# GpSimd makes the high half of the second normalisation by a cast of the normalised value, in place of a second activation on ScalarE

## The chip, the cores and the metric

The kernel runs on one core of a Trainium2 chip. The metric is the device time in microseconds (us) of one execution. In the profile the engines are PE (TensorE's matmuls) and PEld (its weight loads), DVE (VectorE), ACT (ScalarE), POOL (GpSimd) and SP (SyncE, which only issues transfers here). L492 is line 492 of the kernel before.

## What is computed

The input is 64 sequences of 256 frames with 192 features. Three layers follow one another, with residual sums:

```python
h = _L0_tok_ref(x, ...)                        # tanh scores, softmax over windows of 4 frames (stride 2),
                                               # weighted sum, projection: 127 rows of 192 per sequence
h = h + _L0_attn_ref(_layernorm(h), ...)       # 12 heads over a shared latent of rank 64
h = h + _L0_ffn_ref(_layernorm(h), ...)        # gated mixture: 8 experts (2 of them used per row) and a shared one

def _layernorm(x, axis=-1, eps=1e-05):
    m = jnp.mean(x, axis=axis, keepdims=True)
    v = jnp.var(x, axis=axis, keepdims=True)
    return (x - m) / jnp.sqrt(v + eps)
```

The change concerns the second `_layernorm`, the one in front of the mixture of experts.

## The kernel before

The 127 rows of a sequence lie on the partitions, its 192 features along the free axis. All 64 sequences stay in one tile `res` in SBUF. Most products are made in two f16 halves: a value is split into a high half, rounded to f16, and a low half, which is the rest. TensorE then multiplies halves.

The program is written by hand, one instruction stream for each engine, and semaphores join them. A first part, the walk, is a loop of 78 steps (`it` = 0 to 77) in which each engine works on many sequences at once, each at another stage: in step `it` POOL weighs the windows of sequence `it - 5`, makes the first normalisation of `it - 8` and finishes the second of `it - 13`. The order inside a step is the order of the calls in each engine's function `step`. An engine runs its stream in order and stands still at a wait. After the walk the experts run over 16 groups of four sequences, from about 560 us on.

In a step POOL makes, in this order: the low half of the second normalisation (L492); the variance of two sequences at once, its power -1/2 and the first shift (L437, L449, L456); the high and low half of the first normalisation (L472, L478) from xn1, which ScalarE makes in between (L590); a copy of the latent (L485); the weighing of windows (L405); the second shift (L463); two sums (L415, L424). In steps 21 to 49 it ends with one instruction that makes the high half of a piece of the experts' weights (L524 for w2, L529 for w3 and w1). VectorE makes the low halves of these weights (L875 and others) in steps 23 to 47.

The second normalisation before: ScalarE computes it twice from `res`, with scale `rstd` and bias `shift`. `second_hi` (L675) writes it into the first 192 columns of `z2` as f16, and after three copies of the latent (L609, L614, L621) `second_norm` (L666) writes it into `xn2` as f32. In the next step POOL's `second_lo` (L492) writes `xn2 - z2` high into the other half of `z2`. TensorE then transposes `z2`, three pieces of 128 columns, for the gate and the experts (L1192). `second_lo` waits for both results of ScalarE, and `z2` and `xn2` have two buffers each.

On the other engines these matter: VectorE's statistics (L1009 and, for the mean and variance, L1017, on which POOL's variance waits); VectorE's split of the row maxima (L971, L978), whose result TensorE transposes (L1272) near the start of its step; ScalarE's copies of the query halves (L629) and its exponentials (L649).

Of the kernel before, what the change touches and what calls it, by code (L numbers as in the profile page):

```python
# [39 lines left out]
ACT = mybir.ActivationFunctionType  # L40
AX = mybir.AxisListType

B, S, D = 64, 256, 192
# [19 lines left out]
LAG = 4  # L63
# [18 lines left out]
def on(n):  # L82

    return 0 <= n < B


def upto(n):

    return min(n, B - 1) + 1
# [13 lines left out]
def audio_tower(nc, x, x_t, w_tok, b_tok, v_tok, vb_tok, p_tok, attn_w, attn_vb, core, head_res,  # L103
                gate_w, gate_b, w1, w3, w2, eye, out):
    with ExitStack() as ctx:
        def sb(name, shape, dt=F32):
            return ctx.enter_context(nc.sbuf_tensor(name, shape, dt))
# [4 lines left out]
        def sem(name):  # L112
            return ctx.enter_context(nc.semaphore(name))
# [61 lines left out]
        res = sb("res", [P, B, D])  # L175
        stats = sb("stats", [P, 2, 6])
        mv = sb("mv", [P, 2, 2, 2])
        shift = sb("shift", [P, 2, 2])
        rstd = sb("rstd", [P, 2, 2])
        vpe = sb("vpe", [P, 2])  # L180
        xn1 = sb("xn1", [P, 2, D])
        xn2 = sb("xn2", [P, 2, D])
        z1 = sb("z1", [P, 2, 2 * D], F16)
        z2 = sb("z2", [P, 2, 2 * D], F16)
# [41 lines left out]
        for name, width in sizes:  # L226
# [12 lines left out]
        s = {n: sem(n) for n in (  # L239

            "tok_params", "attn_params", "head_params", "w1_params", "w3_params", "w2_params",
            "amax_part", "amaxT_psum", "amax_diag", "amax_psum", "ffn_amax", "ffn_rows", "ffn_top", "ffn_all", "prep", "consts", "tok_ready", "attn_ready", "heads_ready", "ffn_scaled",
            "ffn_hi", "ffn_lo", "zd_in0", "zd_in1", "zd_in2",

            "xT_in0", "xT_in1", "wins_in0", "wins_in1", "shifted0", "shifted1",
            "max_rows0", "max_rows1", "max_rows2", "spread0", "spread1", "spread2",

# [142 lines left out]
        def _(pool):  # L390
# [36 lines left out]
            def both(n):  # L427

                return 0 <= n < B + LAG

            def variance(n):

                if both(n):
                    pool.wait_ge(s["mv1"], upto(n))
                    if n >= LAG:
                        pool.wait_ge(s["mv2"], n - LAG + 1)
                    pool.tensor_tensor(vpe[:], mv[:, n % 2, :, 1], eps[0:P, :].to_broadcast([P, 2]),  # L437
                                       ALU.add).then_inc(s["vpe_done"], 1)

            def power_of(n):  # L440

                if both(n):
                    pool.wait_ge(s["vpe_done"], n + 1)
                    if n >= 2:
                        pool.wait_ge(s["xn1"], upto(n - 2))
                    if n >= LAG + 2:
                        pool.wait_ge(s["z2_hi"], n - LAG - 1)
                        pool.wait_ge(s["xn2"], n - LAG - 1)
                    pool.tensor_tensor(rstd[:, n % 2, :], vpe[:], minus_half[0:P, :].to_broadcast([P, 2]),  # L449
                                       ALU.pow).then_inc(s["rstd_done"], 1)  # L450

            def first_shift(n):

                if on(n):
                    pool.wait_ge(s["rstd_done"], n + 1)
                    pool.tensor_scalar(shift[:, n % 2, 0:1], mv[:, n % 2, 0, 0:1], rstd[:, n % 2, 0:1], -1.0,  # L456
                                       ALU.mult, ALU.mult).then_inc(s["shift1"], 1)
# [8 lines left out]
            def first_hi(n):  # L466

                if on(n):
                    pool.wait_ge(s["xn1"], n + 1)
                    if n >= 2:  # L470
                        pool.wait_ge(s["z1T_psum"], n - 1)
                    pool.tensor_copy(z1[:, n % 2, 0:D], xn1[:, n % 2, :]).then_inc(s["z1_hi"], 1)  # L472

            def first_lo(n):

                if on(n):
                    pool.wait_ge(s["z1_hi"], n + 1)
                    pool.tensor_tensor(z1[:, n % 2, D:2 * D], xn1[:, n % 2, :], z1[:, n % 2, 0:D],  # L478
                                       ALU.subtract).then_inc(s["z1_done"], 1)

            def latent_copy(n):

                if on(n):
                    pool.wait_ge(s["lat_hi"], n + 1)
                    pool.tensor_copy(lat_b[0:R, n % RING, :], lat_a[0:R, n % RING, :]).then_inc(s["lat_copied"], 1)  # L485

            def second_lo(n):

                if on(n):
                    pool.wait_ge(s["xn2"], n + 1)  # L490
                    pool.wait_ge(s["z2_hi"], n + 1)
                    pool.tensor_tensor(z2[:, n % 2, D:2 * D], xn2[:, n % 2, :], z2[:, n % 2, 0:D],  # L492
                                       ALU.subtract).then_inc(s["z2_done"], 1)
# [10 lines left out]
                                       ALU.subtract).then_inc(s["inner_lo_done"], 1)  # L504

            def step(it):
                second_lo(it - 13)
                variance(it - 8)
                power_of(it - 8)
                first_shift(it - 8)  # L510
                first_hi(it - 8)
                first_lo(it - 8)
                latent_copy(it - 9)
                weigh(it - 5)
                second_shift(it - 8)
                halve(it - 5)
                pool_up(it - 5)

                if it in HI_SPLITS:
                    name, m = HI_SPLITS[it]  # L520
                    pool.wait_ge(s["ffn_scaled"], 1)
                    if name == "w2":
                        part = slice(2 * m, min(2 * m + 2, NE))
                        pool.tensor_scalar(w2_hi[:, part, :], w2_raw[:, part, :], inverse[:, W2:W2 + 1], None,  # L524
                                           ALU.mult).then_inc(s["ffn_hi"], 1)
                    else:
                        (c, raw, hi, lo), tile = ffn[name], m // 4
                        cols = slice(m % 4 * FW // 12, (m % 4 + 1) * FW // 12)
                        pool.tensor_scalar(hi[:, tile, cols], raw[:, tile, cols], inverse[:, c:c + 1], None,  # L529
                                           ALU.mult).then_inc(s["ffn_hi"], 1)  # L530

                if it == B + 12:
                    inner_los(0, 0)
# [16 lines left out]
        def _(act):  # L550
# [109 lines left out]
            def second_norm(n):  # L660

                if on(n):
                    act.wait_ge(s["shift2"], n + 1)
                    if n >= 2:
                        act.wait_ge(s["z2_done"], n - 1)
                    act.activation(xn2[:, n % 2, :], res[:, n, :], ACT.Identity, bias=shift[:, (n + LAG) % 2, 1:2],  # L666
                                   scale=rstd[:, (n + LAG) % 2, 1:2]).then_inc(s["xn2"], 1)

            def second_hi(n):

                if on(n):
                    act.wait_ge(s["shift2"], n + 1)
                    if n >= 2:
                        act.wait_ge(s["z2T_psum"], n - 1)
                    act.activation(z2[:, n % 2, 0:D], res[:, n, :], ACT.Identity, bias=shift[:, (n + LAG) % 2, 1:2],  # L675
                                   scale=rstd[:, (n + LAG) % 2, 1:2]).then_inc(s["z2_hi"], 1)

            def copy_z2T(n):

                if on(n):  # L680
# [26 lines left out]
            def step(it):  # L707
                copy_ctxT(it - 11)
                query_hi(2, it - 9)
                copy_z1T(it - 8)  # L710
                exps(0, it - 10)
                second_hi(it - 12)
                latent_low_rows(it - 8)
                latent_high_rows(it - 8)
                latent_again(it - 8)
                second_norm(it - 12)
                exps(1, it - 10)
                copy_h(it - 6)
                query_hi(0, it - 8)
                copy_maxT(it - 9)  # L720
                exps(2, it - 10)
                first_norm(it - 7)
                window_exp(it - 3)
                query_hi(1, it - 8)
                tanh(it - 1)
                copy_pooledT(it - 5)
                copy_z2T(it - 13)

                part = LOADS.get(it)
                if part == "w2":  # L730
                    act.dma_start(w2_raw, w2).then_inc(s["w2_params"], 16)
                elif part == "w3":
                    act.dma_start(w3_raw, w3.rearrange("p (a n) -> p a n", a=3)).then_inc(s["w3_params"], 16)
                elif part == "w1":
                    act.dma_start(w1_raw, w1.rearrange("p (a n) -> p a n", a=3)).then_inc(s["w1_params"], 16)
                if it == B + 11:
                    silus(0, 0)
                if it == B + 12:
                    inner_his(0, 0)
                    silus(1, 1)  # L740
                if it == B + 13:
                    inner_his(1, 1)
# [809 lines left out]
```

## Time and profile before

| | before |
|---|---|
| median of 3 runs | 1027.72 us (1022.72 to 1033.29) |
| profiled execution | 1025.71 us, its span 1023.9 us |
| granted TensorE clock, mean | 0.994 |
| PE busy | 966.0 us (94%), 8611 instructions |
| DVE busy | 807.9 us (79%), 2576 instructions |
| ACT busy | 692.7 us (68%), 1715 instructions |
| POOL busy | 618.7 us (60%), 1057 instructions |

The shares are means over two very different parts. In the walk all four engines are busy most of the time; in the expert part TensorE is, and the others follow it. A wait in the trace is put down to the instruction that released it. "Idle" in a row is the time that the engine stood still in front of that instruction. A matmul's end is modelled, so TensorE's own rows are read by their starts and by the waits between them. In the chain of waits, "issue" is time in which the engine waited for nothing that the trace shows.

### The profile page before, as it was taken

The page shows a single profiled execution, that of the slowest core. Times are in us where ns is not written, and L with a number is a line of the kernel's source. Part 1 is how long each engine was busy: PE and PEld are TensorE (multiplying, and loading weights), DVE is VectorE, ACT ScalarE, POOL GpSimd, SP SyncE. Part 2 cuts the span into 40 slices and gives each one's busy share as a digit, 9 for nine tenths or more (in the row PEclk, how much of TensorE's full clock was granted, in tenths as well). Part 3 has the DMA queues.
Part 4 walks back from the last instruction along what each step waited for, and adds up shares of the span by engine and source line. Part 5 has one row for each costly group of instructions (what it writes and reads, how often), then busy time and mean ns, then how long its engine had stood idle before and what let it go on. Part 6 is the DMA issues. An engine that isn't in the chain of part 4 may idle for free.

```text
span 1023.9 us, 27302 instructions
## 1 busy us (share of the span) xinstructions
PE 966.0 (94%) x8611; PEld 690.7 (67%) x8611; DVE 807.9 (79%) x2576; ACT 692.7 (68%) x1715; POOL 618.7 (60%) x1057
## 2 busy tenths in 40 slices
PE   4599999999999999999998899999999999999997
PEld 3578877778877888888775455656555556556564
DVE  4499888899889988888886598777776777777776
ACT  1279988899989999999997534454444444444543
POOL 3477778888888888777863434444444444444443
PEclk9999999999999999999999899999999999999999
DMA  6556555555555556656533000000000000000001
GB/s 199 183 146 159 149 147 146 144 152 153 149 144 147 146 145 164 153 148 163 142 88 79 14 19 11 20 18 20 18 19 20 19 18 20 19 20 19 19 17 32
DMA packets 82956, 91.81 MB, mean 90 GB/s; under 512 B 28319, under 2 KB 73983, under 8 KB 82559
## 3 DMA queue, kind: packets, MB, share of 16 engines
q1 hardware_dynamic: 82383, 85.64, 32.4%
q10 hardware_dynamic: 432, 4.42, 1.1%
q8 instruction: 72, 1.18, 0.5%
q14 instruction: 69, 0.57, 0.2%
HBM read 43.79 MB, written 6.24 MB: 49 GB/s over the span
## 4 chain that ended last, share of the span: by engine, by line
PE 60%; DVE 17%; issue 8%; POOL 5%; ACT 4%; DMA 3%; SPq 3%; POOLq 0%; DVEq 0%; ACTq 0%
PE tok_b L1181 12%; PE s_bank L1181 9%; PE pool_b L1181 8%; PE max_b L1181 6%; PE lat_b_ L1181 6%; PE q_bank L1181 5%; PE ctx_b L1181 4%; PE turn_b L1181 4%; PE ctx_b L1338 3%; DVE row_max L961 2%; DVE res L1044 2%; DMA q_b<-max_hlT 2%; DVE stats L1009 2%; SPq L300 1%; DMA score<-score 1%
## 5 line engine op out<-in xcount | busy, mean ns | idle before, releaser
L503 POOL TENSOR_TENSOR q_b<-q_b,q_a 128x254 f16<-128x254 f32 x288 | 187.0, 670 | 259.4 <-ACT q_a L704 259.3
L704 ACT ACTIVATE q_a<-q_b 128x254 f16<-128x254 f32 x288 | 115.7, 415 | 111.5 <-DVE q_b L1032 111.5
L961 DVE TENSOR_REDUCE row_max<-max_b 127x4 f32<-127x508 f32 x192 | 131.4, 684 | 35.1 <-PE max_b L1181 33.2
L1181 PE MATMUL tok_b<-w_tok_s,xT 96*128 96x192 f32 (+1 forms) x512 | 121.4, 364 | 21.3 <-DVE score L885 14.3
L649 ACT ACTIVATE stage<-s_bank,exp_scale 127x508 f32<-127x508 f32 x192 | 131.7, 686 | 13.9 <-PE s_bank L1181 12.9
L1032 DVE SCALAR_TENSOR_TENSOR q_b<-lat_b_,inner_scale,q_a 128x254 f32<-128x254 f32 x144 | 62.7, 477 | 90.2 <-ACT q_a L693 90.0
L693 ACT ACTIVATE q_a<-tok_b,power 128x508 f32<-128x508 f32 x72 | 49.2, 683 | 108.6 <-PE tok_b L1181 108.6
L1181 PEld LDWEIGHTS tok_b<-w_tok_s,xT 96*128 96x128 f32 (+1 forms) x512 | 89.0, 206 | 24.4 <-issue 16.9
L405 POOL TENSOR_TENSOR wins<-wins,win_e 127x768 f32<-127x768 f32 x64 | 93.4, 1460 | 19.4 <-issue 11.9
L954 DVE TENSOR_TENSOR q_lows<-q_bank,q_pair 128x254 f16<-128x254 f32 x192 | 79.3, 413 | 4.7 <-ACT q_pair L629 2.1
L629 ACT ACTIVATE q_pair<-q_bank 128x254 f16<-128x254 f32 x192 | 72.5, 378 | 10.2 <-PE q_bank L1181 8.4
L1181 PE MATMUL s_bank<-q_a,lat_a 128*127 128x508 f16 x192 | 74.3, 387 | 4.8 <-DMA q_b<-max_hlT 4.3
L1181 PE MATMUL max_b<-lat_d,q_pair 128*127 128x254 f16 x384 | 76.7, 281 | 1.8 <-ACT q_pair L629 0.9
L1032 DVE SCALAR_TENSOR_TENSOR q_b<-s_bank,inner_scale,q_a 128x254 f32<-128x254 f32 x144 | 62.7, 477 | 17.1 <-PE s_bank L1181 16.7
L1181 PE MATMUL s_bank<-q_b,lat_b 128*127 128x508 f16 x192 | 72.6, 378 | 0.0
L1181 PE MATMUL q_bank<-lat_a,head_hi 128*128 128x127 f16 x384 | 64.2, 220 | 4.6 <-DVE lat_a L935 2.7
L415 POOL TENSOR_TENSOR half<-wins 127x384 f32<-127x384 f32 x64 | 63.6, 994 | 0.6
L1181 PE MATMUL q_bank<-lat_a,head_lo 128*128 128x127 f16 x384 | 63.7, 219 | 0.0
L1181 PE MATMUL tok_b<-z2T,w_hi 128*128 128x508 f16 x216 | 59.8, 385 | 0.0
L1181 PE MATMUL s_bank<-z2T,w_hi 128*128 128x508 f16 x216 | 59.0, 381 | 0.0
L1181 PE MATMUL pool_b<-z2T,w_hi 128*128 128x508 f16 x216 | 58.5, 378 | 0.0
L1181 PE MATMUL lat_b_<-z2T,w_hi 128*128 128x508 f16 x216 | 58.3, 378 | 0.0
(198 smaller groups left out, 3046.8 us busy)
## 6 DMA issues: line engine op xcount, KB each, us to landing
wins<-in_x SPq DMA_DIRECT2D x64, 384.0 KB, 3.3
q_a<-q_pair SPq DMA_DIRECT2D x256, 95.2 KB, 2.2
xT<-in_x_t SPq DMA_DIRECT2D x64, 192.0 KB, 3.7
q_b<-q_lows SPq DMA_DIRECT2D x128, 95.2 KB, 2.2
out<-res SPq DMA_DIRECT2D x15, 336.0 KB, 2.6
z2T<-in_w ACTq DMA_DIRECT2D x2, 1728.0 KB, 7.5
q_pair<-z2T SPq DMA_DIRECT2D x32, 63.5 KB, 2.4
score<-score SPq DMA_DIRECT2D x64, 1.0 KB
```

What stands on the lines that cost most here:

```text
L405: pool.tensor_tensor(wins[0:P, n % 2, :, :], wins[0:P, n % 2, :, :], win_e[:, n % 2, :].unsqueeze(2).to_broadcast([P, PL, D]), ALU.mult).t ...
L415: pool.tensor_tensor(half[:], wins[0:P, n % 2, 0:2, :], wins[0:P, n % 2, 2:4, :], ALU.add).then_inc(s["half_done"], 1)
L503: pool.tensor_tensor(inner_lo[:, half_, part], inner[:, half_, part], inner_hi[:, half_, part], ALU.subtract).then_inc(s["inner_lo_done"], 1)
L629: act.activation(q_pair[:, n % 2, u * 2 * P:(u + 1) * 2 * P], q_bank[:, 0:2 * P], ACT.Copy).then_inc(s["q_hi"], 1)
L649: act.activation(probs[:, (NU * n + u) % 4, :], s_bank[0:P, 0:UW], ACT.Exp, scale=exp_scale[0:P, :]).then_inc(s["exp_done"], 1)
L693: act.activation(silu[:, half_, :], banks[half_][:, 0:TB * P], ACT.Silu, scale=power[:, W1:W1 + 1]).then_inc(s["silu_done"], 1)
L704: act.activation(inner_hi[:, half_, part], inner[:, half_, part], ACT.Copy).then_inc(s["inner_hi_done"], 1)
L954: dve.tensor_tensor(q_lows[:, n % 2, cols], q_bank[:, 0:2 * P], q_pair[:, n % 2, cols], ALU.subtract).then_inc(s["q_lo"], 1)
L961: dve.tensor_reduce(row_max[:, n % 2, :].rearrange("p (a q) -> p q a", a=2)[:, 2 * u:2 * u + 2, :], max_bank[0:P, 0:UW].rearrange("p (q a ...
L1032: dve.scalar_tensor_tensor(inner[:, half_, part], banks[2 + half_][:, part], inner_scale[:], silu[:, half_, part], ALU.mult, ALU.mult).the ...
L1181: return pe.matmul(out_, lhsT, rhs, start=start, stop=stop)
L1338: last = pe.matmul(ctx_bank[32 * h:32 * h + HV, u * P:(u + 1) * P], vals[:, n % 2, u * U + h, :], probs[:, (NU * n + u) % 4, h * P:(h + 1) ...
```

## The change

ScalarE's `second_hi` is removed, and `second_norm` takes its place in ScalarE's step, ahead of the three copies of the latent. POOL gets a `second_hi` of its own at the start of its step, just ahead of `second_lo`: a cast of `xn2` to f16 into `z2`. It waits for `xn2` and for the transposes that read the same buffer of `z2` two sequences earlier. `second_lo` then waits for the cast alone, and `power_of` for `xn2` alone.

```diff
             def power_of(n):
...
                     if n >= LAG + 2:
-                        pool.wait_ge(s["z2_hi"], n - LAG - 1)
                         pool.wait_ge(s["xn2"], n - LAG - 1)
...
+            def second_hi(n):
+
+                if on(n):
+                    pool.wait_ge(s["xn2"], n + 1)
+                    if n >= 2:
+                        pool.wait_ge(s["z2T_psum"], n - 1)
+                    pool.tensor_copy(z2[:, n % 2, 0:D], xn2[:, n % 2, :]).then_inc(s["z2_hi"], 1)
+
             def second_lo(n):
 
                 if on(n):
-                    pool.wait_ge(s["xn2"], n + 1)
                     pool.wait_ge(s["z2_hi"], n + 1)
...
             def step(it):
+                second_hi(it - 13)
                 second_lo(it - 13)
...
-            def second_hi(n):
-
-                if on(n):
-                    act.wait_ge(s["shift2"], n + 1)
-                    if n >= 2:
-                        act.wait_ge(s["z2T_psum"], n - 1)
-                    act.activation(z2[:, n % 2, 0:D], res[:, n, :], ACT.Identity, bias=shift[:, (n + LAG) % 2, 1:2],
-                                   scale=rstd[:, (n + LAG) % 2, 1:2]).then_inc(s["z2_hi"], 1)
-
...
                 exps(0, it - 10)
-                second_hi(it - 12)
+                second_norm(it - 12)
                 latent_low_rows(it - 8)
                 latent_high_rows(it - 8)
                 latent_again(it - 8)
-                second_norm(it - 12)
                 exps(1, it - 10)
```

On POOL, around the boundary of two steps in the part with weight splits, the rows before are these (operation, output and inputs, shape, and the semaphores waited for; `z` stands for z1 and z2, `xn` for xn1 and xn2):

```order
L424 TENSOR_TENSOR pooled<-half 127x192 [waits pooledT_psum,half_done]
L529 TENSOR_SCALAR w_hi<-z2T,inverse 128x288 [waits ffn_scaled]
L492 TENSOR_TENSOR z<-xn,z 127x192 [waits z2_hi,xn2]
L437 TENSOR_TENSOR vpe<-mv,eps 127x2 [waits mv2,mv1]
L449 TENSOR_TENSOR rstd<-vpe,minus_half 127x2 [waits z2_hi,xn2,xn1,vpe_done]
L456 TENSOR_SCALAR shift<-mv,rstd 127x1 [waits rstd_done]
```

And at the same place with the change, with the changed file's line numbers:

```order
L424 TENSOR_TENSOR pooled<-half 127x192 [waits pooledT_psum,half_done]
L536 TENSOR_SCALAR w_hi<-z2T,inverse 128x288 [waits ffn_scaled]
L492 CAST z<-xn 127x192 [waits z2T_psum,xn2]
L498 TENSOR_TENSOR z<-xn,z 127x192 [waits z2_hi]
L437 TENSOR_TENSOR vpe<-mv,eps 127x2 [waits mv2,mv1]
L448 TENSOR_TENSOR rstd<-vpe,minus_half 127x2 [waits xn2,xn1,vpe_done]
L455 TENSOR_SCALAR shift<-mv,rstd 127x1 [waits rstd_done]
```

A cast now stands between the step's last instruction and the subtract, and the subtract waits for the cast. On ScalarE, from the first exponential of a step to the second, the rows before are:

```order
L649 ACTIVATE stage<-s_bank,exp_scale 127x508 [waits ctx_psum,s_psum]
L675 ACTIVATE z<-res,shift,rstd 127x192 [waits z2T_psum,shift2]
L609 ACTIVATE lat_d<-lat_b_ 64x127 [waits max_psum,lat_psum]
L614 ACTIVATE lat_d<-lat_b_ 64x127
L621 ACTIVATE lat_a<-lat_b_ 64x127 [waits s_psum]
L666 ACTIVATE xn<-res,shift,rstd 127x192 [waits z2_done,shift2]
```

And with the change, again with its own line numbers:

```order
L656 ACTIVATE stage<-s_bank,exp_scale 127x508 [waits ctx_psum,s_psum]
L673 ACTIVATE xn<-res,shift,rstd 127x192 [waits z2_done,shift2]
L616 ACTIVATE lat_d<-lat_b_ 64x127 [waits max_psum,lat_psum]
L621 ACTIVATE lat_d<-lat_b_ 64x127
L628 ACTIVATE lat_a<-lat_b_ 64x127 [waits s_psum]
```

One of the two activations over `res` is gone, and the other stands ahead of the copies. The streams of PE, DVE and SP are the same in both.

## Rows read from the trace of the kernel before

**Rows 1.** Stretches: length; busy PE, PEld, DVE, ACT, POOL; granted clock, DMA share, GB/s.
```profile
79.87:153.07 73.20, 69.58 (x764) 58.93 (x762) 64.48 (x238) 67.16 (x181) 55.70 (x101) 1.00 0.59 150
153.07:380.51 227.44, 220.92 (x2384) 181.09 (x2383) 203.52 (x725) 206.78 (x560) 198.44 (x337) 1.00 0.57 148
380.51:532.31 151.80, 148.07 (x1663) 125.04 (x1661) 131.75 (x477) 144.51 (x394) 118.00 (x219) 1.00 0.57 145
...
600.00:1024.00 424.00, 415.30 (x2978) 245.55 (x2976) 313.20 (x845) 200.97 (x407) 176.07 (x272) 1.00 0.07 19
```

**Rows 2.** POOL's groups, 153.07 to 380.51: busy us, mean ns, idle before, releaser.
```profile
L424 POOL TENSOR_TENSOR pooled<-half 127x192 f32<-127x192 f32 x28 | 19.1, 680 | 2.2
...
L472 POOL CAST z<-xn 127x192 f16<-127x192 f32 x28 | 9.6, 343 | 18.1 <-ACT xn L590 18.1
...
L437 POOL TENSOR_TENSOR vpe<-mv,eps 127x2 f32<-127x2 f32 x28 | 5.4, 192 | 1.3 <-DVE mv L1017 1.3
```

**Rows 3.** POOL in order of time, one step: start, length, operation, idle before.
```profile
324.16 0.54 POOL L492 TENSOR_TENSOR z<-xn,z 127x192 f16<-127x192 f32 x1
324.66 0.18 POOL L437 TENSOR_TENSOR vpe<-mv,eps 127x2 f32<-127x2 f32 x1
...
326.66 0.34 POOL L472 CAST z<-xn 127x192 f16<-127x192 f32 x1 [0.65 <-ACT xn L590]
327.09 0.55 POOL L478 TENSOR_TENSOR z<-xn,z 127x192 f16<-127x192 f32 x1
...
331.24 1.00 POOL L529 TENSOR_SCALAR w_hi<-z2T,inverse 128x288 f16<-128x288 f32 x1
332.23 0.54 POOL L492 TENSOR_TENSOR z<-xn,z 127x192 f16<-127x192 f32 x1
```

**Rows 4.** ScalarE's groups in the same stretch.
```profile
L675 ACT ACTIVATE z<-res,shift,rstd 127x192 f16<-127x192 f32 x28 | 15.8, 563 | 0.0
L590 ACT ACTIVATE xn<-res,shift,rstd 127x192 f32<-127x192 f32 x28 | 15.3, 547 | 9.7 <-POOL shift L456 9.1
```

**Rows 5.** POOL in order of time, a step without weight splits.
```profile
410.29 0.55 POOL L492 TENSOR_TENSOR z<-xn,z 127x192 f16<-127x192 f32 x1 [0.21 <-ACT xn L666]
411.11 0.19 POOL L437 TENSOR_TENSOR vpe<-mv,eps 127x2 f32<-127x2 f32 x1 [0.26 <-DVE mv L1017]
...
417.00 0.60 POOL L424 TENSOR_TENSOR pooled<-half 127x192 f32<-127x192 f32 x1
417.81 0.55 POOL L492 TENSOR_TENSOR z<-xn,z 127x192 f16<-127x192 f32 x1 [0.21 <-ACT xn L666]
```

**Rows 6.** TensorE's waits, 380.51 to 525.13: us in total, times, longest.
```profile
PE s_bank L1181 <- DMA q_b<-max_hlT: 1.4, 3, 0.7
PE lat_b_ L1272 <- DVE max_hl L978: 1.3, 3, 0.5
```

**Rows 7.** POOL in order of time, at two places.
```profile
249.65 1.01 POOL L529 TENSOR_SCALAR w_hi<-z2T,inverse 128x288 f16<-128x288 f32 x1
...
307.72 0.54 POOL L492 TENSOR_TENSOR z<-xn,z 127x192 f16<-127x192 f32 x1
```

**Rows 8.** VectorE's L978 in order of time, at three places.
```profile
250.02 0.15 DVE L978 SCALAR_TENSOR_TENSOR max_hl<-row_max,max_hl 127x12 f16<-127x12 f32 x1
...
307.83 0.45 DVE L978 SCALAR_TENSOR_TENSOR max_hl<-row_max,max_hl 127x12 f16<-127x12 f32 x1
...
410.42 0.45 DVE L978 SCALAR_TENSOR_TENSOR max_hl<-row_max,max_hl 127x12 f16<-127x12 f32 x1
```

**Rows 9.** Chain of waits, 525 to 605: start, us, what.
```profile
532.55 0.34 DVE max_hl L978
...
539.73 0.07 DVE max_hl L978
...
546.99 0.34 DVE max_hl L978
...
567.50 0.43 issue
```

## The prediction

> **What bounds the kernel now.** I read the table of stretches first, then who waits for whom in each, then single steps. The attention walk is a loop of 78 steps; POOL's step begins where L492, the low half of the second normalisation, starts, and I cut the stretches there [rows 1]. The reader should see that after 600 us TensorE is busy 415.3 of 424.0 us and the expert part runs at its own pace; the edit touches nothing there. Steps 22 to 49 (153.07 to 380.51 us, 28 steps, 8.12 us each) end with one weight-splitting instruction on POOL (L524 or L529). I call them loaded. Steps 50 to 69 (380.51 to 532.31, 20 steps, 7.59 each) have none, and I call them plain.
>
> In the loaded steps POOL is busy 198.4 of 227.4 us [rows 1], and the groups show what the rest is: 18.1 us in front of L472 for ScalarE's first normalisation L590, once in each of 28 steps, 1.3 us in front of L437 for VectorE's statistics, and hand-overs from one POOL instruction to the next [rows 2]. The 18.1 us is no slack: L590 itself waits for POOL, 9.1 us in all for POOL's shift [rows 4], so shift, L590 and L472 are one round trip of 0.65 us within POOL's own sequence. One step shows it: from L492 at 324.16 to L492 at 332.23 the instructions follow without a gap but the 0.65 [rows 3]. POOL with that round trip is a closed loop and sets 8.07 us there.
>
> In the plain steps POOL waits 0.21 us for ScalarE's xn2 in front of L492 and 0.26 us for VectorE in front of L437 [rows 5]. TensorE waits 2.7 us in the 144.6 us of the first 19 of these steps [rows 6]. So the plain steps are TensorE's, and they take 7.52 us (410.29 to the next L492 at 417.81).
>
> **The change, part by part.** *ScalarE loses L675*, 28 times 563 ns in the loaded steps [rows 4], 64 times in all. ScalarE arrives ahead of POOL's shift in the loaded steps, and TensorE paces the plain ones, so this is costed at nothing; what hides it is the wait of L590 for POOL, and where that wait is gone it would be worth up to 0.56 us a step.
>
> *ScalarE's second_norm moves* ahead of the three small latent copies, into the place of the removed instruction, so xn2 is ready about a microsecond earlier. It is no longer what POOL waits for: in the plain steps 0.21 us of waiting goes. It issues no DMA; the latent copies behind it start where they did, as its length (547 ns for the twin L590) is that of the one removed.
>
> *POOL gains a cast* of 127x192 f32 to f16. The same operation on the same shape is L472: 343 ns in the mean [rows 2], and the subtract that needs its result starts 0.43 us after it (326.66 to 327.09) [rows 3]. That is the price I take, because the new pair, cast and then dependent subtract, is that pair again. Queued behind it on POOL are the subtract, then variance, power, shift; and ScalarE's L590, and behind L590 the second query copy, wait for that shift. The two waits on z2_hi that fall away on POOL cost nothing today.
>
> In the loaded steps there is no cover: 28 x 0.43 = 12.0 us. Five of the 28 steps had a wait for VectorE before L437, 1.3 us together [rows 2], which the later arrival swallows, and with it the overlap of 0.04 us that L437 otherwise has (324.66 against 324.16 + 0.54) [rows 3]: 1.5 us. So +10.5 us.
>
> In the plain steps the cast fits: 0.21 + 0.26 us of waiting, and about 0.06 of overlap, against 0.43, so 0.1 us a step is left and TensorE keeps the pace. The same holds for steps 13 to 21, where POOL is busy 55.7 of 73.2 us [rows 1]. The first 12 steps have no second normalisation.
>
> In the drain after 532 us the earlier xn2 helps a little. VectorE's L978 lies on the chain there, with 0.34 us in two steps and 0.07 in another [rows 9], and it is long where POOL's L492 runs beside it. With xn2 a microsecond earlier the subtract is over before: 2 x 0.27 = 0.5 us. And 0.43 us of the chain (567.50) passes while L675 runs ahead of L666 in the last tile. Together -1.0 us.
>
> Sum: 1025.71 + 10.5 - 1.0 = 1035.2 us, made against the profiled execution. That one lies 2.0 us under the median of the three runs shown (1027.72; the runs span 1022.72 to 1033.29), and the same 9.5 us on the median gives 1037.2. I take 1036.
>
> Bounds of the cast: if the next instruction overlapped it by 0.04 us, as L437 does L492, it would cost 0.34 - 0.04 = 0.30 a step, 28 x 0.30 - 1.5 = 6.9 us. If it also suffered a stretch like that of L424, 680 ns here against 600 in a plain step [rows 2, 5], rising to 0.2 us in its worst steps as an estimate, 28 x 0.63 - 1.5 = 16.1. I stay with 0.43, which is the nearest row.
>
> **A lock between POOL and VectorE.** L978 reads two SBUF operands of 12 columns and takes 0.45 us when it starts beside the two-input subtract L492, ending where that ends (307.83 + 0.45 against 307.72 + 0.54). Beside the one-input L529 it takes 0.15 [rows 7, 8]. The Trainium skill, "SBUF — State Buffer", section "SBUF: two separate sides", says that a VectorE instruction with two SBUF inputs and any GpSimd instruction that reads SBUF take a shared port pair as an exclusive lock, the first to start holding it to its end. By that rule the cast would hold L978 up as well; the row beside L529 does not agree, the one beside L492 does.
>
> What this does here: in a plain step L978 starts 0.13 us after L492 (410.42 against 410.29) [rows 5, 8], thus 0.34 after POOL's previous end. Now the subtract starts about 0.41 after that end, so L978 goes first and is 0.30 us shorter. TensorE does not gain, being full. But the margin is only 0.07 us.
>
> **The rivals.** *Forecast*, chance 0.58: POOL's loop pays in the loaded steps, elsewhere nothing: 1033 to 1039.
>
> *Partly hidden*, 0.18: cast and subtract close up, or the stretch of L424 by VectorE goes as POOL's phase shifts (28 x 0.08 = 2.2 us). For it: L424 is 600 ns where VectorE splits nothing. Against it: the dependent pair L472, L478 is 0.43 apart in every row. With the 6.9 us bound: 1025.7 + 6.9 - 1.0 = 1031.6.
>
> *Lock lost*, 0.18: in the plain steps the subtract starts just ahead of L978, which then ends at 0.98 after POOL's previous end and not at 0.79. TensorE's transpose behind L978 has no slack, so 0.19 x 20 = 3.8 us more: 1039. For it: the margin of 0.07. Against it: POOL's phase can settle either way. The skill's rule named above, by which the cast holds the lock too, makes such a collision likelier.
>
> *ScalarE paces*, 0.06, the other side: ScalarE is busy 206.8 of 227.4 us in the loaded steps [rows 1]. If it set their pace, each would lose 0.56 us and stay above TensorE's 7.52: 28 x 0.56 = 15.7, so 1010. It decides if L472 ever waits longer than the round trip of 0.65, that is if ScalarE is late at L590. The rows show the contrary: L590 waits for POOL [rows 4].
>
> **How the numbers follow.** Three runs of the kernel before differ by 1%, so 1% is about what can be told from no change; the bounds are 1017.4 and 1038.0. The forecast's cases divide at the upper bound, 0.38 below and 0.20 above. Within 1%: 0.38 + 0.18 = 0.56. Slower: 0.20 + 0.18 = 0.38. Faster: 0.06. The range runs from the partly hidden case on a low run, 1028, to the upper bound of the cast, 1025.7 + 16.1 + 2.0 = 1044; it leaves out about 2 in 10.
>
> **What would show it.** In the changed profile the new cast should take 0.34 us and the subtract follow 0.43 after its start. The loaded steps should be 8.39 to 8.50 us, POOL without a wait but the 0.65, and ScalarE's wait at L590 longer (0.33 a step in the mean now [rows 4], by 0.5 or more). Plain steps should stay at 7.52 us, with L978 at 0.15. If the loaded steps keep 8.12, POOL was not their bound, and the forecast falls; if plain steps grow, the lock rival holds.

## The result, and the profile after

| | before | after |
|---|---|---|
| median of 20 runs | 1028.35 us (1022.72 to 1033.98) | 1035.99 us (1032.88 to 1040.41) |
| ratio to before | 1 | 1.0082, 95% interval 1.0068 to 1.0097 |
| profiled execution | 1025.71 us | 1039.46 us |
| loaded steps 22 to 49 | 227.44 us | 237.97 us |
| plain steps 50 to 69 | 151.80 us | 151.99 us |

The kernel became slower by 0.82%; the two medians alone differ by 7.6 us, 0.74%, which lies in the interval. The profiled execution after lies 3.5 us above its median and the one before 2.6 us under its own, so the two traces differ by more than the medians do. 4.2 us of that difference stand ahead of step 22, which starts at 157.26 us against 153.07. In the seven kernels below in which POOL keeps the weight splits it starts anywhere between 152.4 and 155.8 us. In the trace after, step 21 alone takes 11.47 us against 9.19, and TensorE waits 1.2 us in it for a transfer of queries (at 152.75 us), where the trace before shows no such wait in that step; whether the change has a part in that is not shown. The comparison that counts is by stretches.

Table of stretches of the changed kernel, with the columns of [rows 1], for the loaded and the plain steps:

```profile
157.26:395.23 237.97, 229.41 (x2384) 180.56 (x2383) 205.01 (x725) 200.56 (x532) 207.84 (x365) 1.00 0.55 141
395.23:547.22 151.99, 147.03 (x1652) 124.00 (x1651) 128.87 (x473) 139.07 (x370) 123.79 (x238) 1.00 0.57 143
```

The loaded steps are 10.53 us longer for the 28, and the granted clock is 1.00 in both. POOL has 28 more instructions there and 9.4 us more busy time, about 28 casts of 339 ns. ScalarE has 28 fewer, but its busy time fell by only 6.2 us, 0.22 us for each activation of 539 to 563 ns, because activations overlap in the trace: before, L621 starts at 330.61 us and lasts 0.26, and L666 starts at 330.76.

POOL's groups in the same 237.97 us (columns as in [rows 2]; the changed file's L492 is the new cast, L498 the subtract, and L471 the cast of the first normalisation, L472 before):

```profile
L424 POOL TENSOR_TENSOR pooled<-half 127x192 f32<-127x192 f32 x28 | 19.1, 680 | 2.2
L498 POOL TENSOR_TENSOR z<-xn,z 127x192 f16<-127x192 f32 x28 | 15.4, 551 | 2.4
L471 POOL CAST z<-xn 127x192 f16<-127x192 f32 x28 | 9.6, 344 | 18.2 <-ACT xn L597 18.2
L492 POOL CAST z<-xn 127x192 f16<-127x192 f32 x28 | 9.5, 339 | 0.0
L437 POOL TENSOR_TENSOR vpe<-mv,eps 127x2 f32<-127x2 f32 x28 | 5.5, 196 | 0.0
```

The cast is 339 ns, and 2.4 us of hand-over stand ahead of the subtract, which had none before. The 1.3 us of waiting for VectorE ahead of L437 [rows 2] are gone, and L424 is exactly as long as it was, 680 ns.

One loaded step of the changed kernel on POOL in order of time (columns as in [rows 3]):

```profile
335.88 0.33 POOL L492 CAST z<-xn 127x192 f16<-127x192 f32 x1
336.31 0.55 POOL L498 TENSOR_TENSOR z<-xn,z 127x192 f16<-127x192 f32 x1
336.81 0.20 POOL L437 TENSOR_TENSOR vpe<-mv,eps 127x2 f32<-127x2 f32 x1
...
338.82 0.34 POOL L471 CAST z<-xn 127x192 f16<-127x192 f32 x1 [0.65 <-ACT xn L597]
...
343.41 1.01 POOL L536 TENSOR_SCALAR w_hi<-z2T,inverse 128x288 f16<-128x288 f32 x1
344.38 0.34 POOL L492 CAST z<-xn 127x192 f16<-127x192 f32 x1
```

The step is 8.50 us, with the same 0.65 us round trip and no other wait; the subtract starts 0.43 us after the start of the cast. On ScalarE the group of the first normalisation, L590 before and L597 now, shows where much of its idle time went [rows 4]:

```profile
L597 ACT ACTIVATE xn<-res,shift,rstd 127x192 f32<-127x192 f32 x28 | 15.3, 548 | 21.1 <-POOL shift L455 21.1
```

It waits 21.1 us for POOL's shift where it waited 9.1: 12.0 us more, in steps that are 10.5 us longer in all and with 6.2 us less to do.

### The profile page after: what moved, and what is told of

The parts are those of the page before. It is cut to its first block, busy times and chain, and to the rows that moved or that the text cites. A ratio compares the mean times of both kernels' runs of the same rounds, so it can differ in the third digit from the quotient of the medians.

```text
span 1037.7 us, 27176 instructions
## 1 busy us (share of the span) xinstructions
PE 972.6 (94%) x8611; PEld 690.5 (67%) x8611; DVE 806.0 (78%) x2576; ACT 678.3 (65%) x1651; POOL 639.4 (62%) x1121
## 4 chain that ended last, share of the span: by engine, by line
PE 46%; POOL 22%; DVE 10%; issue 9%; ACT 5%; DMA 4%; SPq 3%; POOLq 0%; DVEq 0%; ACTq 0%
PE tok_b L1178 10%; PE pool_b L1178 7%; PE s_bank L1178 7%; PE lat_b_ L1178 5%; POOL wins L405 5%; PE max_b L1178 4%; PE ctx_b L1178 4%; PE q_bank L1178 4%; PE turn_b L1178 3%; POOL half L415 3%; POOL rstd L448 3%; POOL w_hi L536 2%; POOL pooled L424 2%; ACT xn L597 2%; DVE res L1041 2%
## 5 line engine op out<-in xcount | busy, mean ns | idle before, releaser
L405 POOL TENSOR_TENSOR wins<-wins,win_e 127x768 f32<-127x768 f32 x64 | 93.5, 1462 | 19.6 <-issue 12.2
L415 POOL TENSOR_TENSOR half<-wins 127x384 f32<-127x384 f32 x64 | 63.7, 996 | 0.5
L1178 PEld LDWEIGHTS max_b<-lat_d,q_pair 128*127 128x127 f16 x384 | 45.0, 137 | 21.3 <-ACT q_pair L636 14.5
```

What stands on the lines that cost most here:

```text
L405: pool.tensor_tensor(wins[0:P, n % 2, :, :], wins[0:P, n % 2, :, :], win_e[:, n % 2, :].unsqueeze(2).to_broadcast([P, PL, D]), ALU.mult).t ...
L415: pool.tensor_tensor(half[:], wins[0:P, n % 2, 0:2, :], wins[0:P, n % 2, 2:4, :], ALU.add).then_inc(s["half_done"], 1)
L1178: return pe.matmul(out_, lhsT, rhs, start=start, stop=stop)
```

## The experiments

All ratios are to the kernel before, run on the same chip as the experiment. The stretches of the experiments run from the variance (L437 before) of step 22 to that of step 50, and on to that of step 70; cut there, before has 227.45 us in the loaded steps and 152.10 in the plain ones, after 237.97 and 152.84. Calm steps are plain steps of the commonest length, which no late transfer or extra wait has made longer.

**The cast added, nothing taken from ScalarE** (`e1_cast_added`), against the changed kernel:

```diff
+            def spare_hi(n):                   # writes z2_spare, a part of stage that nobody reads
+                if on(n):
+                    act.wait_ge(s["shift2"], n + 1)
+                    act.activation(z2_spare[:, n % 2, :], res[:, n, :], ACT.Identity, bias=..., scale=...)
...
-                second_norm(it - 12)
+                spare_hi(it - 12)
                 latent_low_rows(it - 8)
                 latent_high_rows(it - 8)
                 latent_again(it - 8)
+                second_norm(it - 12)
```

> The cast and subtract on POOL as in the changed kernel, but ScalarE keeps its second activation, into a spare place that nobody reads, and second_norm keeps its old place. It tells the price of the cast apart from the relief of ScalarE. Theory (POOL's closed loop sets the loaded steps 22 to 49, ScalarE's 0.56 us is worth nothing there): these 28 steps take 238 us as in the changed kernel (237.97), 8.39 to 8.50 each, and the total is 1035 to 1038, ratio to before 1.006 to 1.011. Rival (ScalarE paces the walk, and its relief hid part of the price): each loaded step is up to 0.56 us longer than in the changed kernel, up to 254 us for the 28, and the total goes to 1040 or more. For the plain steps 50 to 69: if TensorE paces them nothing changes against the changed kernel; if ScalarE does, they grow by some tenths.

Measured: 1035.5 us, ratio 1.0103 (1.0086 to 1.0120). Its stretches, and POOL in two plain steps:

```profile
154.66:392.46 237.80, 229.47 (x2385) 180.79 (x2384) 204.89 (x726) 207.33 (x561) 207.71 (x365) 1.00 0.54 141
392.46:544.56 152.10, 149.69 (x1660) 123.32 (x1660) 131.38 (x477) 143.48 (x393) 124.25 (x238) 1.00 0.57 145
```

```profile
406.80 0.34 POOL L493 CAST z<-xn 127x192 f16<-127x192 f32 x1 [0.20 <-ACT xn L674]
...
414.43 0.34 POOL L493 CAST z<-xn 127x192 f16<-127x192 f32 x1 [0.20 <-ACT xn L674]
```

The loaded steps are those of the changed kernel within 0.2 us, though ScalarE is 6.8 us busier in them. ScalarE's relief is worth nothing there. The calm plain steps are 7.63 us here, with the cast waiting 0.20 us for xn2, which comes late with second_norm in its old place, and 7.37 to 7.41 in the changed kernel. Yet the plain stretch is no longer, 152.10 us against 152.84, because the changed kernel has eleven plain steps of 7.67 us and more.

**ScalarE's activation taken away, no cast added** (`e2_no_hi`, against the changed kernel, so that second_norm keeps its early place). The high half of `z2` stays zero, so the experts get the second normalisation in one rounded half:

```diff
-                    (eps[:], 1e-5), (minus_half[:], -0.5), (lat_d[:], 0.0), ...
+                    (eps[:], 1e-5), (minus_half[:], -0.5), (z2[:], 0.0), (lat_d[:], 0.0), ...
...
-                second_hi(it - 13)
                 second_lo(it - 13)             # waits for xn2 and z2T_psum itself
```

> ScalarE's second activation is gone and nothing takes its place: the high half of z2 stays zero, set once, and the subtract writes the rounded value into the low half, so the second normalisation reaches the experts in one half only. It shows the relief of ScalarE alone. Theory: the loaded steps are POOL's as before, 7.96 to 8.07 without a low split of VectorE beside, so the 28 take 225 to 227 us (227.45 before), and only the waits for xn2 in the plain steps go; total 1023 to 1028, ratio 0.996 to 1.000. Rival (ScalarE paces): loaded steps fall towards 7.5 and plain steps under 7.4; total 1018 or less, ratio under 0.99.

Measured: 1022.69 us, ratio 0.9984 (0.9968 to 1.0001).

```profile
154.36:382.10 227.74, 221.34 (x2386) 181.15 (x2384) 203.79 (x725) 200.41 (x533) 198.70 (x337) 1.00 0.57 148
382.10:531.51 149.41, 146.68 (x1663) 124.97 (x1662) 127.48 (x479) 140.15 (x374) 117.47 (x218) 1.00 0.58 148
```

The loaded steps did not move with 6.5 us less on ScalarE. The plain ones fell by 2.7 us; the calm ones are at 7.41 to 7.44 us. That was not expected by the theory, which had them at TensorE's 7.52. Two things differ from before in them: ScalarE has less work, and VectorE's max_lo (L978 before, the low half of the row maxima) takes 0.15 to 0.18 us and not 0.45. This run doesn't tell them apart.

**The order of ScalarE's two activations alone** (`e9_order_alone`), against the kernel before:

```diff
-                second_hi(it - 12)
+                second_norm(it - 12)
                 latent_low_rows(it - 8)
                 latent_high_rows(it - 8)
                 latent_again(it - 8)
-                second_norm(it - 12)
+                second_hi(it - 12)
```

> The kernel before with ScalarE's two activations of the second normalisation exchanged: second_norm ahead of the three latent copies, second_hi behind them, no work added or taken away. It tells the earlier xn2 apart from the relief of ScalarE, which together were worth 1.6 us in e2_no_hi. Theory: POOL's subtract waits for both results, so the order alone changes nothing: 28 steps 227 to 228 us, plain steps 7.52, ratio 0.998 to 1.002. Rival (the earlier xn2 is what helped): ratio below 0.998, plain steps under 7.5.

Measured: 1026.57 us, ratio 0.9994 (0.9979 to 1.0008); loaded steps 227.59 us. The order alone gives nothing that can be told in the total; the plain stretch, 153.57 us against 152.10, is 1.5 us longer. VectorE's max_lo in two plain steps:

```profile
451.58 0.52 DVE L978 SCALAR_TENSOR_TENSOR max_hl<-row_max,max_hl 127x12 f16<-127x12 f32 x1
...
459.17 0.52 DVE L978 SCALAR_TENSOR_TENSOR max_hl<-row_max,max_hl 127x12 f16<-127x12 f32 x1
```

L978 is 0.52 us there against 0.45 [rows 8], and the step is 7.59 against 7.52: longer by the same 0.07.

**The change undone in the loaded steps alone** (`e8_cast_in_plain`, against the changed kernel): ScalarE makes the high half of sequences 9 to 36 as before, POOL casts the others.

```diff
+FIRST, COUNT = 9, 28                           # loaded(n): FIRST <= n < FIRST + COUNT
...
-                if on(n):                      # POOL's second_hi
+                if on(n) and not loaded(n):
...                                             # second_lo waits for whichever engine made the high half
...                                             # ScalarE gets back its second_hi of the kernel before
-                second_norm(it - 12)
+                (second_hi if loaded(it - 12) else second_norm)(it - 12)
                 latent_low_rows(it - 8)
                 latent_high_rows(it - 8)
                 latent_again(it - 8)
+                if loaded(it - 12):
+                    second_norm(it - 12)
```

> The change undone in the loaded steps 22 to 49 alone: there ScalarE makes the high half as before, in the other steps POOL casts it. Theory: the loss lies in these steps alone, so 28 steps are back at 227 to 228 us, and the rest is as in the changed kernel, a little better than before; total ratio to before 0.996 to 1.000. Rival (the cast costs in all steps, or where the walk starts and ends): the ratio stays above 1.003.

Measured: 1025.31 us, ratio 0.9993 (0.9978 to 1.0008).

```profile
156.34:384.68 228.34, 221.76 (x2388) 181.59 (x2387) 204.37 (x727) 207.36 (x561) 199.24 (x339) 1.00 0.58 147
```

The whole loss goes with the casts of 28 sequences; the other 36 cost nothing that can be told.

**The price of the new instruction raised** (`e7_cast_two_inputs`), against the changed kernel:

```diff
-                    pool.tensor_copy(z2[:, n % 2, 0:D], xn2[:, n % 2, :]).then_inc(s["z2_hi"], 1)
+                    pool.tensor_tensor(z2[:, n % 2, 0:D], xn2[:, n % 2, :],
+                                       vals[:, 0, 0, HD:HV].to_broadcast([P, D]),   # a column of ones
+                                       ALU.mult).then_inc(s["z2_hi"], 1)
```

> The changed kernel with the cast made as a product with a column of ones, two inputs and the same result: the price of POOL's new instruction is raised from 0.34 to about 0.55 us, that of the subtract of the same shape. Theory: every loaded step pays the 0.21 in full, 28 steps 237.97 + 5.9 = 243.9 us, total 1041 to 1043, ratio to before 1.013 to 1.017; in the plain steps POOL's loop passes 7.52 and adds up to 0.2 x 20 = 4 us more. Rival (the loss has another cause than POOL's time): 28 steps stay at 238, total 1036. VectorE's max_lo beside the new instruction should wait to its end (up to 0.55 us) as beside the subtract.

Measured: 1038.55 us, ratio 1.0128 (1.0101 to 1.0155). Its loaded steps, and the new instruction's group:

```profile
153.70:396.36 242.66, 229.97 (x2384) 180.90 (x2384) 205.89 (x725) 200.63 (x533) 212.78 (x366) 1.00 0.54 138
```

```profile
L492 POOL TENSOR_TENSOR z<-xn,vals 127x192 f16<-127x192 f32 x28 | 14.0, 502 | 0.0
```

The instruction is 502 ns, 0.163 us more than the cast, so 28 x 0.163 = 4.6 us; the steps grew by 242.66 - 237.97 = 4.7. What POOL is given, each loaded step pays in full. I had priced it at 0.21 more, so the ratio was expected slightly higher. The calm plain steps pay it too: they are 7.54 to 7.56 us here and 7.37 to 7.41 in the changed kernel. max_lo waits beside the new instruction as expected: in loaded steps it takes up to 0.42 us and ends 0.02 to 0.03 after it (at 291.53 us and later).

**POOL's round trip filled** (`e3_after_filled`, against the changed kernel; `e4_before_filled` makes the same edit in the kernel before):

```diff
                 first_shift(it - 8)
+                second_shift(it - 8)
+                latent_copy(it - 9)
                 first_hi(it - 8)
                 first_lo(it - 8)
-                latent_copy(it - 9)
                 weigh(it - 5)
-                second_shift(it - 8)
                 halve(it - 5)
```

> The changed kernel with POOL's second shift (0.26) and latent copy (0.28) moved between the first shift and the first cast, where POOL waits 0.65 us for ScalarE's L590. No work is added or taken away. Theory (that round trip is part of POOL's loop): the loop gets 0.45 to 0.5 us shorter, loaded steps go from 8.39 to 8.50 to 7.9 to 8.1, the 28 steps to 223 to 227 us, total 1021 to 1027, ratio to before 0.993 to 0.999. Rival (the loss comes from z2 reaching TensorE later, or from ScalarE): order within POOL's step changes nothing, 28 steps 238 us, total 1036.

> The kernel before with the same two POOL instructions moved into the round trip. Theory: POOL's loop falls from 7.96 to 8.07 to about 7.5 to 7.6 in the loaded steps; then the loop of VectorE and TensorE, which was at 8.06 beside low splits, or ScalarE at about 7.5, takes over: 28 steps 213 to 225 us, total 1012 to 1025, ratio 0.985 to 0.998. Rival (POOL was not the bound before the change, VectorE and TensorE were): the 28 steps stay at 227 us and the total at 1028.

Measured: `e3_after_filled` 1025.53 us, ratio 1.0007 (0.9993 to 1.0022); `e4_before_filled` 1017.03 us, ratio 0.9917 (0.9895 to 0.9939). Loaded steps, of the first and then of the second:

```profile
153.75:384.54 230.79, 225.75 (x2383) 180.86 (x2382) 201.18 (x723) 199.63 (x532) 211.16 (x366) 1.00 0.56 145
```

```profile
152.88:374.07 221.19, 217.03 (x2381) 181.77 (x2380) 201.16 (x722) 206.06 (x561) 202.04 (x337) 1.00 0.59 151
```

POOL's groups in those steps of `e3_after_filled`:

```profile
L415 POOL TENSOR_TENSOR half<-wins 127x384 f32<-127x384 f32 x28 | 28.0, 999 | 2.2
L424 POOL TENSOR_TENSOR pooled<-half 127x192 f32<-127x192 f32 x28 | 21.6, 773 | 2.2
L471 POOL CAST z<-xn 127x192 f16<-127x192 f32 x28 | 9.7, 346 | 5.4 <-ACT xn L597 5.4
```

No work was taken away, yet the loaded steps lost 7.2 us in the changed kernel and 6.3 in the kernel before. That shows that the round trip lay in POOL's loop and that this loop was the bound already before the change. The gain in `e3_after_filled` is smaller than expected, and the groups say why: the round trip's wait fell by 18.2 - 5.4 = 12.8 us, but L415 now stands directly behind L405, whose result it reads, and waits 2.2 us where the second shift used to lie between them; and L424 grew from 680 to 773 ns, 2.5 us. That leaves 8.1 of the 12.8, close to the 7.2.

`e4_before_filled` is faster than both kernels, by 0.8% than the one before. Not every loaded step was POOL's alone there: in five, POOL waited 0.26 us for VectorE.

**The weight splits moved to ScalarE** (`e5_splits_on_act`, against the changed kernel; `e6_splits_on_act_filled` has the filled round trip as well):

```diff
...                                             # the same for w2
-                    pool.tensor_scalar(hi[:, tile, cols], raw[:, tile, cols], inverse[:, c:c + 1], None,
-                                       ALU.mult).then_inc(s["ffn_hi"], 1)
+                    act.activation(hi[:, tile, cols], raw[:, tile, cols], ACT.Copy,      # end of ScalarE's step
+                                   scale=inverse[:, c:c + 1]).then_inc(s["ffn_hi"], 1)
```

> The changed kernel with the high halves of the experts' weights (one instruction at the end of steps 21 to 49) made by ScalarE at the end of its step, not by POOL. Theory (POOL's loop sets the loaded steps): without 1.0 us of split the loop is 7.4, ScalarE, which waited 35.6 us in these 28 steps of the changed kernel (1.27 each), takes a split of an estimated 0.6 us, and the steps fall from 8.50 to 7.5 to 7.9: 28 steps 210 to 222 us, total 1010 to 1021, ratio to before 0.985 to 0.996. Rival (ScalarE was as full as POOL): 28 steps 238 us or more, total 1036 or more. Rival (VectorE and TensorE bind at 8.06 beside the low splits): 28 steps 222 to 226, total 1021 to 1025.

> As e5_splits_on_act, and POOL's second shift and latent copy lie in the round trip to ScalarE as in e3_after_filled. Theory: POOL's loop is then at about 7.05 and no longer the bound, so this gains little over e5_splits_on_act, 0 to 4 us, and in the plain steps nothing; total 1008 to 1020. If POOL's loop still sets the loaded steps of e5_splits_on_act, the gain is 28 x 0.35 = 9.8 us as in e3_after_filled.

Measured: 1027.43 us, ratio 1.0011 (0.9998 to 1.0024), and 1025.51 us, ratio 0.9999 (0.9982 to 1.0016). Loaded steps of `e5_splits_on_act`, and POOL's waits in them:

```profile
153.80:383.79 229.99, 219.88 (x2382) 180.89 (x2381) 204.91 (x722) 210.91 (x560) 182.88 (x336) 1.00 0.57 146
```

```profile
POOL vpe L437 <- DVE mv L1014: 18.3, 28, 1.5
POOL z L471 <- ACT xn L584: 18.1, 28, 0.7
```

POOL now waits 18.3 us for VectorE, so its own sequence is no longer the bound, and the fill adds nothing: 229.87 us in `e6_splits_on_act_filled`. But only 8.0 us came back, where 16 to 28 were expected, and the total of the filled kernel, too, lies above its expected 1008 to 1020. The steps are mostly 7.84 to 8.22 us, two are 8.64 and four 9.0. The chain of waits between 320 and 336 us goes round through four engines: POOL's variance, power and shift, ScalarE from the first normalisation over the split (L723) to the copy L652, TensorE's L1346, VectorE from the attention to the statistics, and back to POOL's variance. So the split that left POOL's sequence lies in the loop that took over. I had taken ScalarE's whole wait in the changed kernel for room. Part of it was only the wait for POOL's shift, and the copy that TensorE waits for now comes later.

## Why the prediction came out as it did

**POOL's loop in the loaded steps: as forecast.** +10.5 us was the sum, and 10.53 is what the stretch shows. Every part of it is in the rows: 339 ns and 0.43 us to the subtract, 8.39 to 8.51 us a step from step 28 on (8.36 to 8.84 before that, where w2 is split or L424 takes 0.8 us), the 1.3 us ahead of L437 swallowed. Step by step, the five that had waited for VectorE grew by 0.11 to 0.13 us and the other 23 by 0.41 to 0.45. Four runs carry the cause: without ScalarE's relief the same 237.8 us, with a dearer instruction 4.7 us more for 4.6 us of work, without the 28 casts 228.3, and with the round trip filled 7.2 less.

**The total: partly luck.** 1036 stood against a measured 1035.99, but it was a choice between 1035.2, made against the profiled execution, and 1037.2, made on the median. The change itself was forecast at 9.5 us; the medians give 7.6, the ratio 8.4. The loaded steps came out to the tenth, and the rest gained 2 to 3 us by these figures, not 1.0.

**The removed activation: costed at nothing, probably wrong outside the loaded steps.** In the loaded steps it is worth nothing (`e1_cast_added`, `e2_no_hi`). Outside, the ratios give about 2 us: 1.0103 with the cast alone against 1.0082 with both, and 0.9984 with the removal alone. Their intervals are as wide as that, so the size is an estimate, and its cause stays open: in `e2_no_hi` the plain steps are 2.7 us shorter than before, but between `e1_cast_added` and the changed kernel the plain stretches show no such gain. The upper price of 0.56 us a step was too high in any case, as ScalarE's busy time fell by 0.22. The forecast had 1.0 us, from the drain. The drain cannot be told apart: from the variance of step 70 to that of step 75 it is 32.99 us before and 31.63 after, but 31.98 in `e4_before_filled`, where the second normalisation is as before, and 33.98 in `e9_order_alone`.

**"The plain steps are TensorE's, and they take 7.52 us": this step failed.** POOL in two neighbouring plain steps of the changed kernel:

```profile
496.51 0.34 POOL L492 CAST z<-xn 127x192 f16<-127x192 f32 x1
...
503.88 0.35 POOL L492 CAST z<-xn 127x192 f16<-127x192 f32 x1
```

That is 7.37 us, under what was taken for TensorE's floor, and POOL has no wait in it but the round trip. So here POOL's loop is the bound in the calm plain steps too, which `e7_cast_two_inputs` confirms: 0.163 us more work on POOL, and 0.17 us more a step. TensorE's waits of 2.7 us [rows 6] had hidden shorter ones. Its transpose of the row maxima (L1272, L1269 now) behind the last product of the queries, first before and then in the changed kernel:

```profile
410.86 0.22 PE L1181 MATMUL q_bank<-lat_a,head_lo 128*128 128x127 f16 x1
411.02 0.22 PE L1272 MATMUL lat_b_<-eye,max_hl 127*128 127x127 f16 x1
...
497.32 0.22 PE L1178 MATMUL q_bank<-lat_a,head_lo 128*128 128x127 f16 x1
497.37 0.22 PE L1269 MATMUL lat_b_<-eye,max_hl 127*128 127x127 f16 x1
```

It starts 0.16 us after that product before and 0.05 now: some 0.1 us late behind `max_lo`, which ends at 410.87 [rows 8], and no row of waits lists it. The prediction itself said, of the lock, that this transpose has no slack, and yet that TensorE, being full, would not gain from a shorter `max_lo`. `e9_order_alone`, where `max_lo` and the step grew by the same 0.07 us, speaks for `max_lo` being on that path. It doesn't settle it: `e3_after_filled` has `max_lo` at 0.15 and still takes 7.51. In several of its steps the transpose starts 0.06 us after the product, thus not late at all, and the step is no shorter. ScalarE is a rival that was not tested by itself: it is busy 21.9 of 22.55 us in three calm steps before (402.78 to 425.33 us), with no wait listed. Which engine set the 7.52 us stays open.

**The lock: won in some steps, lost in others.** `max_lo` (L975 now) beside POOL, in a loaded step of the changed kernel (39) and in the plain steps 53 and 63:

```profile
302.01 0.24 DVE L975 SCALAR_TENSOR_TENSOR max_hl<-row_max,max_hl 127x12 f16<-127x12 f32 x1
...
417.84 0.55 DVE L975 SCALAR_TENSOR_TENSOR max_hl<-row_max,max_hl 127x12 f16<-127x12 f32 x1
...
496.91 0.15 DVE L975 SCALAR_TENSOR_TENSOR max_hl<-row_max,max_hl 127x12 f16<-127x12 f32 x1
```

and POOL at the same three places:

```profile
301.89 0.34 POOL L492 CAST z<-xn 127x192 f16<-127x192 f32 x1
...
417.81 0.55 POOL L498 TENSOR_TENSOR z<-xn,z 127x192 f16<-127x192 f32 x1
418.62 0.20 POOL L437 TENSOR_TENSOR vpe<-mv,eps 127x2 f32<-127x2 f32 x1 [0.26 <-DVE mv L1014]
...
496.93 0.55 POOL L498 TENSOR_TENSOR z<-xn,z 127x192 f16<-127x192 f32 x1
```

In 14 of the 20 plain steps `max_lo` takes 0.15 us: in seven of these it goes first by 0.02 to 0.04 us, in the others it mostly comes when the subtract is over. In six it falls behind the subtract and takes 0.44 to 0.55, POOL then waits 0.26 us for VectorE, and five of these steps are 7.67 to 7.69 us and not 7.38 (the sixth is 8.32). So the forecast's "0.15" and the rival's "lock lost" both occur in one run, by a margin smaller than the 0.07 that was worked out. In five more steps, of 7.86 to 8.23 us, POOL waits 0.45 to 0.82 us for VectorE; TensorE waits 2.6 us in all for late transfers of the queries in this stretch. The short and long plain steps cancel: 151.99 against 151.80 us.

At 302.01 `max_lo` ends at 302.25, just after the one-input cast (302.23). The rule of the Trainium skill, "SBUF — State Buffer", section "Who interferes with whom", that a VectorE instruction with two SBUF inputs contends with a GpSimd instruction that reads SBUF, is borne out for the cast. In `e1_cast_added` nearly every plain step shows it: `max_lo` starts 0.14 us after the cast, takes 0.23 and ends 0.03 after it (406.94 + 0.23 against 406.80 + 0.34). Beside L529, which reads SBUF too, the row shows 0.15 [rows 7, 8], and no run here tells why.

**The rivals.** ScalarE did not pace the loaded steps (`e1_cast_added`), and the cast was not partly hidden (the subtract follows 0.43 us after its start, and L424 stayed at 680 ns). The lock was lost in six steps without making the plain stretch longer by more than some tenths.

## What to carry to other kernels

Close the loop of an engine before pricing an edit on it: if its instructions and the round trips in which it waits for its own earlier results add up to the step's length, then what is added there is paid in every step, and the share of time that it is busy (here 87% in the loaded steps) doesn't tell. A helper engine's round trip is a good first place to look for room: two instructions moved into it gave back 0.7 to 0.8% here, and the activation taken from ScalarE alone nothing that can be told (0.9984, interval 0.9968 to 1.0001). And an engine that "never waits" may carry short waits below what the list of waits shows; compare the starts of its instructions with the shortest step found anywhere.

## What the runs showed of the hardware that I had not expected

A 128x288 f32 to f16 scaling takes 536 ns on ScalarE in `e5_splits_on_act` and 1006 ns on POOL before, and yet moving the splits gave back only 8.0 of the 30.0 us that POOL spends on them in the loaded steps of the changed kernel, because a loop through ScalarE took over. An elementwise POOL instruction of 127x192 from f32 to f16 takes 339 to 344 ns with one input and 502 to 551 with two; L424, with two and an f32 result, takes 600 to 800. An activation of 539 to 563 ns that is taken away frees only 0.22 us of ScalarE's busy time, because its neighbours overlap it. VectorE's `max_lo`, which takes 0.15 us alone, takes up to 0.55 beside POOL's subtract and ends 0.03 us after it.
